# A selective-scan and FP4 feed-forward layer on eight cores: the low part of delta times x made by two engines

### What does this kernel compute?

```python
x = silu(conv(x @ in_w.T)); delta = softplus(x @ wd1.T @ wd2.T + wd2_b)
Bm = x @ wb.T; Cm = x @ wc.T; A = -exp(A_log)
def step(h, inp):                     # over the 4096 tokens
    A_bar = exp(dt[..., None] * A)    # 2048 channels x 16 states
    h = A_bar * h + (dt * xt)[..., None] * bt[:, None, :]
    y = einsum('ben,bn->be', h, ct)
y = (y + x * W_D) * silu(skip);  out = resid + y @ out_w.T + ffn
```

### Which lines change?

`early(w)` gives 4/7 of the 64-token blocks, rounded down: 8 of 14 on an even core, 6 of 12 and 5 of 10 on an odd one. GpSimd makes the low part of these at its eighth step, as before; VectorE makes the low part of the other blocks between its scans 9 and 10. A new semaphore, `s_lo`, tells TensorE that they are there (it needs all of them to turn the tile) and lets GpSimd write the next product.

```diff
+        s_lo = Sem(nc, "s_dve_low")
...
+        def early(w):
+
+            return (width(w) // 64 * 4) // 7
...
                     pe.wait_ge(s_dx.sem, 2 * (w + 1))
+                    pe.wait_ge(s_lo.sem, w + 1)
                     t0, nt = part(w, h)
...
+                def late_low_term(v, w):
+                    nb, b0 = width(w) // 64, early(w)
+                    v.wait_ge(s_dx.sem, 2 * w + 1)
+                    v.tensor_tensor(hl[:, b0:nb, 1, :],
+                                    dxt[:, b0 * 64:nb * 64].rearrange("p (a t) -> p a t", t=64),
+                                    hl[:, b0:nb, 0, :], ALU.subtract)._wait_ge(
+                                        s_hi.sem, w + 1).then_inc(s_lo.up())
...
                 d_vector(v)
-                for n in range(NS):
+                for n in range(NS // 2):
+                    diagonal(v, 0, n)
+                late_low_term(v, 0)
+                for n in range(NS // 2, NS):
                     diagonal(v, 0, n)
...
                         gate(v, w - 1)
+                    if n == 10 and w + 1 < U:
+                        late_low_term(v, w + 1)
                     v.wait_ge(s_u.sem, k + 1)
...
                         pool.wait_ge(s_dx.sem, 2 * w)
+                        pool.wait_ge(s_lo.sem, w)
                     pool.tensor_tensor(dxt[:, 0:wd], dtile[w % 2][:, 0:wd], xct[w % 3][:, 0:wd],
                                        ALU.mult)._wait_ge(s_ex.sem, 3 * w + 3).then_inc(s_dx.up())
 
                 def low_term(pool, w):
-                    nb = width(w) // 64
+                    nb = early(w)
                     pool.wait_ge(s_dx.sem, 2 * w + 1)
                     pool.tensor_tensor(hl[:, 0:nb, 1, :],
-                                       dxt[:, 0:width(w)].rearrange("p (a t) -> p a t", t=64),
+                                       dxt[:, 0:nb * 64].rearrange("p (a t) -> p a t", t=64),
                                        hl[:, 0:nb, 0, :], ALU.subtract)._wait_ge(
                                            s_hi.sem, w + 1).then_inc(s_dx.up())
```

### Where does the old version spend its time?

One profiled execution on the slowest core, in us unless ns is written; L12 is line 12 of the kernel. 1 busy time (PEld: TensorE's weight loads), 2 busy tenths in 40 slices (PEclk: granted clock), 3 DMA queues, 4 the chain that ended last, 5 costly groups with the idle time before them and its releaser, 6 DMA issues. The chain is left out here.

```text
span 3097.7 us, 64736 instructions; the slowest of 8 cores (3061.5 to 3097.7 us)
## 1 busy us (share of the span) xinstructions
PE 2050.4 (66%) x24030; PEld 1368.1 (44%) x24030; DVE 2617.3 (84%) x2662; ACT 2289.1 (74%) x3135; POOL 1799.9 (58%) x1553
## 2 busy tenths in 40 slices
PE   1223389997899735666666666574676766777776
PEld 0122255554444424555555555562444433444443
DVE  6988767665888789988998998997999999999984
ACT  6978855554555547899899889895888886877771
POOL 6989822111444363334434534505999998999993
PEclk9999999999999856686676676666989897888878
DMA  5768644446433200100100000005210113221212
GB/s 203 239 194 258 213 147 150 137 135 227 161 124 118 108 31 19 37 20 19 37 19 20 28 29 20 19 2 88 86 35 23 34 34 72 68 71 53 67 43 107
DMA packets 113883, 270.83 MB, mean 87 GB/s; under 512 B 35008, under 2 KB 39392, under 8 KB 111520
## 3 DMA queue, kind: packets, MB, share of 16 engines
q1 hardware_dynamic: 100832, 221.77, 22.7%
q0 software_dynamic: 12736, 44.83, 4.7%
HBM read 185.82 MB, written 80.74 MB: 86 GB/s over the span
## 5 line engine op out<-in xcount | busy, mean ns | idle before, releaser
L1656 DVE TENSOR_TENSOR_SCAN s_hb<-s_ab,h_sb,s_psu 128x768 f32<-128x768 f32 (+1 forms) x512 | 819.1, 1660 | 67.1 <-PE s_psu L1442 49.5
L1227 DVE SCALAR_TENSOR_TENSOR pf_E<-pf_E,pf_psu 128x1344 f32<-128x1344 f32 x512 | 776.6, 1551 | 90.2 <-ACT pf_E L1170 43.2
L1697 POOL TENSOR_TENSOR s_hcb<-s_hb,s_Crep 128x768 bf16<-128x768 f32 (+1 forms) x512 | 766.2, 1526 | 50.8 <-DVE s_hb L1656 46.6
L1170 ACT ACTIVATE pf_E<-pf_D,A_sb 128x1344 f32<-128x1344 f32 x512 | 705.1, 1425 | 92.3 <-DVE pf_E L1227 88.7
L1110 PE MATMUL pf_psu<-pf_Bd,pf_dxT 128*128 128x64 bf16 x10752 | 545.3, 220 | 286.8 <-DVE pf_E L1227 282.6
L1110 PEld LDWEIGHTS pf_psu<-pf_Bd,pf_dxT 128*128 128x128 bf16 x10752 | 488.0, 116 | 364.3 <-issue 362.7
L1617 ACT ACTIVATE s_ab<-s_dt,A_sb 128x768 f32<-128x768 f32 (+1 forms) x512 | 439.2, 871 | 47.9 <-DVE s_hb L1656 46.3
L1442 PE MATMUL s_psu<-s_Bd,s_dxT 128*128 128x64 bf16 x5632 | 282.8, 204 | 198.2 <-DVE s_hb L1656 190.4
L1180 POOL TENSOR_SCALAR pf_dt<-pf_dt 128x512 f32<-128x512 f32 x96 | 127.2, 1325 | 469.9 <-ACT pf_dt L1135 468.4
L1442 PEld LDWEIGHTS s_psu<-s_Bd,s_dxT 128*128 128x128 bf16 x5632 | 242.2, 105 | 342.7 <-issue 328.1
L1452 PE MATMUL s_psy<-s_hcb,eye_sb 128*128 128x512 bf16 (+2 forms) x1024 | 271.6, 358 | 18.6 <-POOL s_hcb L1697 18.1
(11 more groups left out here) (149 smaller groups left out, 3939.0 us busy)
## 6 DMA issues: line engine op xcount, KB each, us to landing
w_xl<-x_pre SPq DMA_DIRECT2D x42, 512.0 KB, 5.4
sxc<-c_xc SPq DMA_DIRECT2D x48, 448.0 KB, 2.5
pf_xct<-sxc SPq DMA_DIRECT2D x16, 1344.0 KB, 6.7
w_x<-wg SPq DMA_DIRECT2D x22, 512.0 KB, 4.6
w_xl<-x_own SPq DMA_DIRECT2D x22, 512.0 KB, 5.0
w_x<-wu SPq DMA_DIRECT2D x22, 512.0 KB, 3.9
w_x<-wdn SPq DMA_DIRECT2D x16, 512.0 KB, 4.8
f_wl<-inwT POOLq DMA_DIRECT2D x16, 512.0 KB, 5.0
```

Of the source, the lines that this page charges most:

```text
L1170: act.activation(out=Eb[k % 4][:], in_=Db[et % 2][:, t0:t0 + CW], func=AF.Exp, scale=A_sb[:, col:col + 1])._wait_ge(b_cs.sem, et + 1).then ...
L1227: v.scalar_tensor_tensor(Eb[k % 4][:], Eb[k % 4][:], 1.0, ps_u[k % 2][:, 0:CW], ALU.mult, ALU.mult, accum_out=acc[:, col, c:c + 1])._wait_ ...
L1656: v.tensor_tensor_scan(hb[k % 4][:, 0:width(w)], ab[k % 4][:, 0:width(w)], ps_u[k % 2][:, 0:width(w)], h0_sb[:, col:col + 1], ALU.mult, AL ...
L1697: pool.tensor_tensor(hcb[k % 4][:, 0:wd], hb[k % 4][:, 0:wd], Crep[:, n, 0:wd], ALU.mult)._wait_ge(s_h.sem, k + 1).then_inc(s_hc.up())
```

### How fast was the old version?

| | |
|---|---|
| time, median of three runs | 3112.69 us (3096.98 to 3188.98) |
| profiled execution, span of its slowest core (core 7) | 3097.7 us |
| spans of the odd cores 1, 3, 5, 7 | 3081.9, 3076.5, 3083.5, 3097.7 us |
| spans of the even cores 0, 2, 4, 6 | 3061.5, 3064.1, 3065.5, 3063.7 us |
| busy on core 7: VectorE, ScalarE, TensorE, GpSimd | 2617.3, 2289.1, 2050.4, 1799.9 us |
| scans of the own scan on core 7 (L1656), 512 | 819.1 us busy, 67.1 us idle before them |
| multiplications by C on core 7 (L1697), 512 | 766.2 us busy, 50.8 us idle before them |
| own scan on core 7 | about 2094 to 3040 us |

### What did the forecast say?

VectorE and GpSimd were taken to share the limit in core 7's own scan; a first-chunk gain of 1 to 4 us and a second-chunk loss of 2 to 6 nearly cancel, giving 3112 us, range 3092 to 3134 us.

### Did it help?

The kernel needs nearly the same time, 0.43% more.

| | before | after |
|---|---|---|
| time, median | 3109.34 us | 3113.9 us |
| ratio after to before | | 1.0043, 95% interval 1.0027 to 1.0059 |
| even core, median | 3063.4 us | 3105.1 us |
| odd core, median | 3090.6 us | 3089.2 us |
| profiled execution, spans of cores 0, 2, 4, 6 | 3061.5, 3064.1, 3065.5, 3063.7 us | 3101.9, 3106.6, 3110.8, 3103.0 us |

The kernel became 0.4% slower. Under this small number lies a large move: an even core lost about 42 us in the medians (39 to 45 us in the two profiled executions) and is now slower than an odd one, whose median stayed. In the profiled execution before, odd core 7 came last; in the one after it is core 4, an even one, and it was an even core in each of the eight executions behind the medians by core after.

The account below looks back on a forecast made before the run.

Parts of the forecast that it names:

- the term on the even cores: Even cores: 47 subtractions of about 0.47 us, 22 us on VectorE; growth of 5 to 15 us, not setting the end.
- the nearest row: VectorE's gate product over 768 columns, 934 ns, from which the new subtraction was estimated at 0.47 and 0.39 us.
- relief for GpSimd: Own scan, core 7: half the low part leaves GpSimd, 0.82 us of 1.644 or 0.70 of 1.404 per channel tile.
- the strongest way to a faster kernel: GpSimd really paces both chunks on core 7; 23 us return over 31 channel tiles, giving about 3088 us.
- a first chunk 1 to 4 us shorter: Core 7's first chunk: GpSimd falls 12 us, VectorE rises 7 and becomes the limit; 420 becomes 416 to 419 us.
- a second 2 to 6 us longer: Core 7's second chunk: VectorE rises 6 us, GpSimd already had slack, waiting hides a part; loss of 2 to 6 us.

### Why the prediction missed the outcome

The forecast was no change, 3112 us, with an odd core still setting the time. The measured 3113.9 us lies beside that number, but this is luck: the kernel is 0.4% slower, clear of the noise (1.0027 to 1.0059), and by a way that the forecast ruled out, in that the even cores became the slowest.

The main cause: VectorE's new subtraction, with both inputs in SBUF, doesn't run until the GpSimd operation that is under way has ended. On core 4 it took 1.10 us in the mean, 47 times over, where the few that had nothing to wait for took 0.53 us, on the engine that paces the even cores, and an even core went from 3063.4 to 3105.1 us. On core 4, 43 of the 45 us lie between the start of its first scan and that of its last (1662.1 and 1705.1 us). With one input read from PSUM, and columns, place and output as they were, it took 0.53 us each time, an even core took 3072.0 us, and the whole kernel 0.999 of the time before (0.9971 to 1.0009). So of the 42 us that an even core lost, 33 go with that wait and 9 are left for the work. The wait as VectorE's busy time shows it is 47 x (1.10 - 0.53) = 27 us; the other 6 us aren't split further.

Point by point:

- The step that failed is the size of the term on the even cores. The forecast put "47 such operations of about 0.47 us" on VectorE, a growth of 5 to 15 us, and found that an even core, with 36 us to spare beside core 7, doesn't set the end. Each operation took 1.10 us. The price came from the gate's product as the nearest row. The gate has one input in PSUM and one in SBUF, and the subtraction has two in SBUF; they differ in the one thing that mattered. The growth was 42 us, more than the 27 us that lay between an even and an odd core in the medians, so the other kind of core came to set the time.
- That the work itself would cost about 0.47 us was nearly right: it is 0.53 us, with an input in PSUM as with both in SBUF and nothing to wait for. With the input in PSUM the even cores grew by 9 us, inside the forecast's 5 to 15, though 47 x 0.53 is 25 us. In that kernel VectorE's idle time before its scans on core 4, from 1340 to 3000 us, was 30.3 us in place of 40.4, which hid a part.
- That relief for GpSimd is worth little was right. With only the relief, nobody making the blocks that VectorE had taken over, an even core took 3061.0 us beside 3063.4, an odd one 3091.9 beside 3090.6, and the kernel 1.0009 of the time before (0.9977 to 1.0041). This is also what rules out the strongest way to a faster kernel that the forecast named, that GpSimd really paced both chunks of an odd core and 23 us would return. The relief itself was taken too large: with half of the columns GpSimd's subtraction took more than half of the time, 1040 ns in place of 1644 in the first chunk of core 7 and 841 in place of 1404 in the second, so 0.60 and 0.56 us came back for a channel tile and not 0.82 and 0.70.
- On the odd cores the forecast was -2 to +5 us, a first chunk 1 to 4 us shorter and a second 2 to 6 us longer. Their median moved by -1.4 us, but that agreement is luck as well: their times go with the clock granted to their TensorE, and at 0.845 or more they grew from 3078.0 to 3087.9 us, at 0.84 or less from 3096.1 to 3101.7, while fewer of them stood at the lower clock. In the two profiled executions the mean of the four grew by 6 us, and both chunks of their own scan got longer, by 7 and 8 us (means of four cores: 478.8 to 485.6 and 420.3 to 428.0 us). The second chunk by core, with the granted clock from 2600 to 3000 us:

  | core | before | after |
  |---|---|---|
  | 1 | 416.9 us at 0.86 | 430.5 us at 0.82 |
  | 3 | 418.3 us at 0.86 | 428.5 us at 0.85 |
  | 5 | 415.4 us at 0.87 | 427.5 us at 0.86 |
  | 7 | 430.4 us at 0.80 | 425.4 us at 0.86 |

  Cores 3 and 5, with nearly the same clock in both, grew by 10 and 12 us, where the forecast had 2 to 6. Core 7, on which the forecast rests, was the one at 0.80, and the slack that its GpSimd showed there (busy 356.36 of 400 us) was smaller on the other three (366 to 371 us busy). The subtraction took 0.89 and 1.26 us in the mean on core 7 in place of the forecast's 0.47 and 0.39. With its operand in PSUM the second chunk took 417.0 to 421.8 us, so there the wait was most of the loss; the first took 484 to 485 us on the two cores with a like clock (475 to 478 before), and what lengthened it is not shown.
- Against these losses of the odd cores stood a gain that the forecast didn't see, in front of the first scan. Before, VectorE built its 16 diagonals without a break, both of their inputs in SBUF, and GpSimd's first product, 1.9 us of work, stood behind them. The timeline of core 1 in the kernel before:

```profile
2097.18 13.99 DVE L1624 TENSOR_TENSOR s_Bd<-s_eye,sd_bt 128x768 bf16<-128x768 bf16 x16 [4.62 <-ACT sd_bt L1006]
2120.26 3.52 DVE L1656 TENSOR_TENSOR_SCAN s_hb<-s_ab,h_sb,s_psu 128x768 f32<-128x768 f32 x2 [9.09 <-PE s_psu L1442]
...
2104.32 8.50 POOL L1673 TENSOR_TENSOR s_dxt<-s_dt,s_xct 128x768 f32<-128x768 f32 x1 [90.44 <-ACT s_dt L1543]
```

and in the changed one:

```profile
2097.84 8.64 DVE L1630 TENSOR_TENSOR s_Bd<-s_eye,sd_bt 128x768 bf16<-128x768 bf16 x8 [4.17 <-ACT sd_bt L1006]
2106.41 1.26 DVE L1645 TENSOR_TENSOR s_hl<-s_dxt,s_hl 128x384 bf16<-128x384 f32 x1
2107.59 7.03 DVE L1630 TENSOR_TENSOR s_Bd<-s_eye,sd_bt 128x768 bf16<-128x768 bf16 x8
2114.54 1.80 DVE L1675 TENSOR_TENSOR_SCAN s_hb<-s_ab,h_sb,s_psu 128x768 f32<-128x768 f32 x1
...
2102.90 1.90 POOL L1693 TENSOR_TENSOR s_dxt<-s_dt,s_xct 128x768 f32<-128x768 f32 x1 [86.51 <-ACT s_dt L1549]
```

  GpSimd's product took 8.50 us before and 1.90 after, and from the first diagonal to the first scan went 23.1 us before and 16.7 after. In the kernel before, three of the four odd cores show 23.1 us and core 7 17.0; in the changed one they show 16.7 to 17.8. With VectorE's subtractions taken out, which makes the 16 diagonals unbroken again, all four were back at 23.0 to 23.2 us, and with the operand in PSUM, where the first subtraction still splits them, all four had 16.7. So up to 6 us came from there, 4 us in the mean of the four profiled odd cores. These cores also began their diagonals 4 us earlier in the mean, after stages that the change doesn't touch; that isn't explained, and between the other kernels the same start differs by as much.
- The sign was in the trace before. The diagonals, VectorE's only repeated operation of the own scan with two inputs in SBUF, took 1078 ns in the median and 5609 at most on core 4:

```profile
L1624 DVE TENSOR_TENSOR s_Bd<-s_eye,sd_bt x48: 1076/1078/5609, 1310.0 to 2449.3; 128x896 bf16<-128x896 bf16 x48
```

  Six of the 48 took more than 1.1 us, while the scans, with one input in PSUM, stayed within 2044 to 2082 ns over 768 of them beside the same GpSimd. The diagonal of 5609 ns began at 1863.91 us and ended 0.95 us after the third of three GpSimd products, at 1868.57. All six ended 0.94 to 0.96 us after a GpSimd operation. This pair of rows says that the subtraction can cost its work plus a part of a GpSimd operation of 1.9 us; how often, it doesn't say.

### What carries over to other kernels?

Before work goes from GpSimd to VectorE, look where its inputs lie. With two tensors in SBUF it waited here for whatever GpSimd operation was running, and beside a GpSimd that was nearly always busy with operations of 1.9 us that was 0.57 us each time in the mean (core 4); with one of them in PSUM there was no such wait. A price for a moved operation is to be taken from a row with its inputs in the same memories and the same neighbour running, not from one with as many columns, and a wide gap between median and maximum of one shape, at 0.0 us of idle time, is a reason to look for such waits. Where two kinds of cores finish within a few per cent of each other, sum the change for both: here a loss of 42 us on the faster kind cost the kernel only 0.4%, and it would have hidden any gain on the slower kind. And where one kind's times go with its granted clock, compare its cores at a like clock before saying that a change cost it nothing.

### What did the runs show of the hardware?

- The wait is booked as busy time. VectorE's subtraction shows 524 to 4707 ns of busy time and 0.0 us of idle time before it, so neither the waits view nor the idle columns tell of it.
- It works both ways. The GpSimd product that comes up while VectorE's subtraction is under way took 2.2 us in place of 1.89 (42 of them on core 4), and GpSimd's product before the first scan took 8.5 to 10.3 us on three odd cores while VectorE built diagonals without a break.
- Waiting didn't always give an engine the next turn. VectorE's subtraction at 1949.30 us on core 4 let the running GpSimd operation and two more go by, and GpSimd's product at 2104.32 us on core 1 waited until the last of the 16 diagonals at 2111.2 and ended 1.65 us later, at 2112.82. In other cases the turn changed at once, and what decides it is left open.
- The scans, with a PSUM operand, a second input in SBUF and the initial value of each channel, never showed such a wait: 2043 to 2082 ns for all 768 on core 4 in the changed kernel.
